# Sums of ternary weights put elsewhere on GpSimd's queue, four rows per partition, and a begin and a last store in parts

## The diff under test

It has four parts. GpSimd no longer starts `s_sum(11)` when the low halves of pair 6 are done, but waits until VectorE has made the first half of the rows of group 1 (`ln_step`); `s_sum(12)` goes behind that stage. Of the sums from down, quarters 6 and 7 leave the end of the first group, and each of the eight pairs of the second group gets one quarter, the last two standing behind them. Each partition holds four neighbouring rows (8 KB in main memory in one piece) instead of one row of each of four tiles. At the begin the last quarter of up's weights is loaded and summed in halves, a mask is moved behind two low parts, and TensorE gets nine extra products of constants around the first weight sum; at the end, the last group is stored in three parts.

```diff
@@ sync: rows per partition, loads and stores @@
+        out_p = out.rearrange("(g p c) d -> g p (c d)", p=P, c=CH)
...
-                u_v = u.rearrange("(t p) d -> p t d", p=P)
+                u_p = u.rearrange("(g p c) d -> g p (c d)", p=P, c=CH)
...
-                        def load(g, src, at):
-                            sp.dma_start(xa[:, slot(g), :, :], src[:, CH * at:CH * at + CH, :]).then_inc(x_in, 16)
+                        def of_group(g):
+                            return xa[:, slot(g), :, :].rearrange("p c d -> p (c d)")
+
+                        def load(g, src):
+                            sp.dma_start(of_group(g), src[g]).then_inc(x_in, 16)
+
+                        def load_next(g):
+                            sp.dma_start(xa[:, slot(g), :, :], out_v[:, 0:CH, :]).then_inc(x_in, 16)
 
                         def store(g):
                             sp.wait_ge(res_done, res_at(g, STEPS[-1]))
-                            sp.dma_start(out_v[:, CH * g:CH * g + CH, :], xa[:, slot(g), :, :]).then_inc(x_out, 16)
+                            if first or g:
+                                sp.dma_start(out_p[g], of_group(g)).then_inc(x_out, 16)
+                            else:
+                                sp.dma_start(out_v[:, 0:CH, :], xa[:, slot(0), :, :]).then_inc(x_out, 16)
+
+                        def store_last(g):
+                            at = STEPS[ORDER.index("P6")]
+                            sp.wait_ge(res_done, res_at(g, at - 2))
+                            sp.dma_start(out_p[g][:, 0:2 * D], xa[:, slot(g), 0:2, :].rearrange("p c d -> p (c d)"))\
+                              .then_inc(x_out, 16)
+                            for column, n in ((1, at), (0, STEPS[-1])):
+                                sp.wait_ge(res_done, res_at(g, n))
+                                cols = slice(HE * column, HE * (column + 1))
+                                sp.dma_start(out_p[g].rearrange("p (c d) -> p c d", c=CH)[:, 2:4, cols], xa[:, slot(g), 2:4, cols])\
+                                  .then_inc(x_out, 16)
...
-                                    sp.dma_start(raw_q(w, q), raws[w][0][:, q * 2048:(q + 1) * 2048])\
-                                      .then_inc(raw_in[4 * w + q], 16)
+                                    for a, b in ((0, 1024), (1024, 2048)) if (w, q) == (0, 3) else ((0, 2048),):
+                                        sp.dma_start(raw_q(w, q)[:, a:b], raws[w][0][:, q * 2048 + a:q * 2048 + b])\
+                                          .then_inc(raw_in[4 * w + q if a == 0 else 12], 16)
...
-                            store(g)
+                            if first or g < NG - 1:
+                                store(g)
+                            else:
+                                store_last(g)
@@ gpsimd: sums of the weights @@
+                                if p == HK - 2:
+                                    pool.wait_ge(ln_step, after(6))
-                                for i in {0: (0, 1), 1: (2, 3), 2: (4,), 3: (5, 6), 4: (7, 8), 5: (9, 10), 6: (11, 12)}.get(p, ()):
+                                for i in {0: (0, 1), 1: (2, 3), 2: (4,), 3: (5, 6), 4: (7, 8), 5: (9, 10), 6: (11,)}.get(p, ()):
                                     s_sum(i)
...
-                            for i in range(13, 16):
+                            for i in range(12, 16):
                                 s_sum(i)
-                            t_sums(5, 8)
+                            t_sums(5, 6)
...
                         def seven(g, ln, between=()):
                             for p in range(HK):
-                                for i in between[p:p + 1]:
+                                if between:
                                     pool.wait_ge(sum_step, after(4 * (HK * g + p) + 4))
-                                    t_sums(*i)
+                                    t_sums(between[p], between[p] + 1)
...
+                            if between:
+                                t_sums(between[-1] + 1, 16)
...
-                            seven(1, 3, ((8, 10), (10, 11), (11, 12), (12, 13), (13, 14), (14, 15), (15, 16)))
+                            seven(1, 3, range(6, 6 + HK))
@@ scalar and vector: sums of the absolute weights, begin @@
-                            abs_sum(0, 3, 1024)
+                            abs_sum(0, 3, 0, 512)
+                            abs_sum(0, 3, 1024, 1536)
...
-                            at = 4 if (w, q) != (0, 3) else 5
-                            nc.vector.tensor_reduce(wsum[:, w, at:at + 1], raw_q(w, q)[:, 1024:2048], AX.X, ALU.add,
-                                                    apply_absolute_value=True).then_inc(abs_half_done, 1)
+                            for n, (at, a, b) in enumerate({(0, 2): ((5, 1024, 2048),), (0, 3): ((6, 512, 1024), (7, 1536, 2048)),
+                                                            (1, 3): ((4, 1024, 2048),)}[w, q]):
+                                dve.wait_ge(raw_in[12 if n else 4 * w + q], 16)
+                                nc.vector.tensor_reduce(wsum[:, w, at:at + 1], raw_q(w, q)[:, a:b], AX.X, ALU.add,
+                                                        apply_absolute_value=True).then_inc(abs_half_done, 1)
...
                             weight_scale(0)
-                            for n in range(2):
-                                mask(n)
-                                combine(n)
+                            mask(0)
+                            combine(0)
                             low_part(2)
                             low_part(3)
+                            mask(1)
+                            combine(1)
@@ tensor: begin @@
+                            def keep_busy(n):
+                                for _ in range(n):
+                                    nc.tensor.matmul(up_ps[1][:, 0:P], ident[:, :], ones[:, :], start=True, stop=True)
+
                             for k in range(KD):
                                 transposes(0, k)
+                            keep_busy(2)
                             weight_sum(0)
+                            keep_busy(7)
```

More of the change, by code:

```diff
@@ L192, in ffn_part @@
                     raw_g = late[:, :]
-                    wsum = sb(ctx, "wsum", [P, 3, 6])
+                    wsum = sb(ctx, "wsum", [P, 3, 8])
                     total = sb(ctx, "total", [P, 3])
@@ L206, in ffn_part @@
                     xlo_done = sems(ctx, "xlo_done", 2)
-                    raw_in = sems(ctx, "raw_in", 12)
+                    raw_in = sems(ctx, "raw_in", 13)
                     abs_done = sem(ctx, "abs_done")
@@ L249, in ffn_part @@
                 OWN = range(5)
-                PARTIAL = (6, 5, 4)
+                PARTIAL = (8, 5, 4)
                 SILU_AT, HALF_AT = 5, (2, 9, 12)
@@ L409, in turn_sums @@
                                                        src.rearrange("p c o d -> p (c o d)")).then_inc(st_turned, 16)
-                        def load(g, src, at):
-                            sp.dma_start(xa[:, slot(g), :, :], src[:, CH * at:CH * at + CH, :]).then_inc(x_in, 16)
+                        def of_group(g):
[4 more added lines that the diff above has]
+                            sp.dma_start(xa[:, slot(g), :, :], out_v[:, 0:CH, :]).then_inc(x_in, 16)
                         def store(g):
                             sp.wait_ge(res_done, res_at(g, STEPS[-1]))
-                            sp.dma_start(out_v[:, CH * g:CH * g + CH, :], xa[:, slot(g), :, :]).then_inc(x_out, 16)
+                            if first or g:
[12 more added lines that the diff above has]
+                                  .then_inc(x_out, 16)
                         if first:
-                            load(0, u_v, 0)
+                            load(0, u_p)
                             for w in (0, 1, 2):
@@ L423, in _ @@
                                         sp.wait_ge(tr_done, after(KD))
-                                    sp.dma_start(raw_q(w, q), raws[w][0][:, q * 2048:(q + 1) * 2048])\
-                                      .then_inc(raw_in[4 * w + q], 16)
+                                    for a, b in ((0, 1024), (1024, 2048)) if (w, q) == (0, 3) else ((0, 2048),):
+                                        sp.dma_start(raw_q(w, q)[:, a:b], raws[w][0][:, q * 2048 + a:q * 2048 + b])\
+                                          .then_inc(raw_in[4 * w + q if a == 0 else 12], 16)
                             sp.wait_ge(x_in, 16)
-                            load(1, u_v, 1)
+                            load(1, u_p)
                             sp.wait_ge(tern_done, N_TERN)
-                            load(2, u_v, 2)
+                            load(2, u_p)
                         else:
-                            load(2, out_v, 2)
+                            load(2, out_p)
                             sp.wait_ge(chunks_out, 16 * CH * NG)
-                            load(1, out_v, 1)
+                            load(1, out_p)
```

(43 more changed lines are left out.)

## The computation

```python
def ternary_quant(w):
    scale = jnp.mean(jnp.abs(w)) + EPS
    q = jnp.clip(jnp.round(w / scale), -1.0, 1.0) * scale
    return w + jax.lax.stop_gradient(q - w)
...
def _L0_ffn_ref(x, W_up, W_gate, W_down):        # 512 -> 2048 -> 512
    wu, wg, wd = ternary_quant(W_up), ternary_quant(W_gate), ternary_quant(W_down)
    up = jnp.einsum('bsd,ed->bse', x, wu)
    gate = jnp.einsum('bsd,ed->bse', x, wg)
    return jnp.einsum('bse,de->bsd', _silu(up) * gate, wd)
...
x = L0_attn_u
x = x + 0.5 * _L0_ffn_ref(_layernorm(x), W_up, W_gate, W_down)
x = x + _L0_attn_ref(_layernorm(x), ...)          # a Mamba-2 block: projection, conv, scan, gate, projection
x = x + 0.5 * _L0_ffn_ref(_layernorm(x), W_up, W_gate, W_down)
```

## Baseline

| what | before |
|---|---|
| time, median of 3 runs | 1796.84 us (1793.09 to 1798.3) |
| profiled execution: time, span | 1796.78 us, 1795.0 us |
| TensorE matmul, busy | 1749.3 us (97%) |
| VectorE, ScalarE, GpSimd, busy | 1340.4, 943.1, 823.2 us |
| first matmul | at 12.82 us |
| end of the last matmul | at 1789.44 us |
| end of VectorE's last instruction | at 1790.23 us |

### Its profile

The page is one execution under the profiler, slowest core; times in us unless marked ns, Lnnn a source line. Parts: engine busy times, 40 slices in busy tenths (PEclk is TensorE's granted clock), DMA queues, the critical chain, the costliest instruction groups (busy, mean ns, idle before and its releaser), DMA issues. The chain is left out here.

```text
span 1795.0 us, 35730 instructions
## 1 busy us (share of the span) xinstructions
PE 1749.3 (97%) x13262; PEld 1287.3 (72%) x13262; DVE 1340.4 (75%) x2316; ACT 943.1 (53%) x1419; POOL 823.2 (46%) x565
## 2 busy tenths in 40 slices
PE   6999999999999989999999999999999999999998
PEld 3578888888888844444444444555888888888887
DVE  7978777787775748778777777557887777877665
ACT  7745647456474455435445535434557465474553
POOL 2856336254262426456456455636244362352533
PEclk9999999999999999999999999999999999999999
DMA  7032120211313031112112111111121311112100
GB/s 328 24 89 43 47 69 29 78 41 47 88 27 115 0 103 33 56 38 65 56 35 67 56 35 45 54 65 42 48 43 47 88 41 47 41 47 65 41 24 24
DMA packets 136028, 104.49 MB, mean 58 GB/s; under 512 B 103952, under 2 KB 103952, under 8 KB 134160
## 3 DMA queue, kind: packets, MB, share of 16 engines
q1 hardware_dynamic: 135952, 103.60, 19.1%
HBM read 49.59 MB, written 25.17 MB: 42 GB/s over the span
## 5 line engine op out<-in xcount | busy, mean ns | idle before, releaser
L474 POOL TENSOR_TENSOR f_hlo<-f_h,f_hhi 128x768 f16<-128x768 f32 x135 | 201.5, 1493 | 604.9 <-ACT f_hhi L651 576.0
L1225 PE MATMUL f_gate_ps<-spare 128*128 128x256 f16 x2688 | 329.7, 272 | 1.2 <-ACT f_gate_ps L719 1.2
L1149 PE MATMUL f_down_ps<-wd,f_hhi 128*128 128x256 fp8e4 x1440 | 318.5, 273 | 0.7 <-DVE xa L846 0.6
L1149 PE MATMUL f_down_ps<-wd,f_hlo 128*128 128x256 fp8e4 x1440 | 318.5, 273 | 0.0
L1225 PEld LDWEIGHTS f_gate_ps<-spare 128*128 128x128 fp8e4 x2688 | 254.8, 97 | 45.9 <-issue 2.2
L1225 PE MATMUL f_up_ps<-spare,wu 128*128 128x256 f16 x1792 | 229.9, 273 | 0.1
L1225 PEld LDWEIGHTS f_up_ps<-spare,wu 128*128 128x128 fp8e4 x1792 | 172.9, 98 | 23.0 <-issue 0.3
L846 DVE SCALAR_TENSOR_TENSOR xa<-f_down_ps,out_scale,xa 128x512 f32<-128x512 f32 x195 | 136.3, 742 | 59.5 <-PE f_down_ps L1149 59.2
L1597 POOL TENSOR_TENSOR s_am<-s_tri,s_al 128x512 f16<-128x512 f16 x128 | 153.1, 1225 | 6.1 <-DVE s_al L1857 6.1
L1149 PEld LDWEIGHTS f_down_ps<-wd,f_hhi 128*128 128x128 f16 x1440 | 140.9, 98 | 18.0 <-issue 1.8
L1149 PEld LDWEIGHTS f_down_ps<-wd,f_hlo 128*128 128x128 f16 x1440 | 140.9, 98 | 16.3
(11 more groups left out here) (230 smaller groups left out, 3298.9 us busy)
## 6 DMA issues: line engine op xcount, KB each, us to landing
res<-xa SPq DMA_DIRECT2D x16, 1024.0 KB, 4.3
xa<-res SPq DMA_DIRECT2D x16, 1024.0 KB, 5.3
xa<-in_u SPq DMA_DIRECT2D x8, 1024.0 KB, 5.2
xa<-res SPq DMA_DIRECT2D x32, 256.0 KB, 2.6
res<-xa SPq DMA_DIRECT2D x32, 256.0 KB, 2.0
spare<-in_w_up SPq DMA_DIRECT2D x4, 1024.0 KB, 10.5
late<-in_w_gate SPq DMA_DIRECT2D x4, 1024.0 KB, 18.1
late<-in_w_in SPq DMA_DIRECT2D x1, 2320.0 KB, 8.2
```

Source lines behind the costliest of these rows:

```text
L474: last = nc.gpsimd.tensor_tensor(hlo[:, p, a:b, :], src, hhi[:, p, a:b, :], ALU.subtract)
L1149: last = nc.tensor.matmul(at, part[:, p, kind, m * P:(m + 1) * P], wd[:, weight, p, :], start=(p == 0 and part is hhi and (m == 0 or name ...
L1225: last = nc.tensor.matmul(acc[:, j * HT:(j + 1) * HT], w[:, k, e * P:(e + 1) * P], xop[part][:, o, k, :, :], start=(fresh and (j, k, part) ...
```

## Measured

Run time stayed within half a per cent, down by 0.2%.

Over 20 runs of each, the changed kernel takes 1793.58 us (1791.27 to 1797.44) and the kernel before 1796.94 us (1793.09 to 1799.9): a ratio of 0.998, with a 95% interval of 0.9974 to 0.9986. So it is 3.4 us faster where 8.8 us were forecast, and lies just outside the end of the range that was nearest to no change. The profiled executions took 1793.89 us (span 1792.1) and 1796.78 us (span 1795.0); in all profiles of this study the time is the span and 1.8 us more.

The account below looks back on a forecast made before the run. The prediction took TensorE to bound the kernel (1749.3 of 1795.0 us busy) and summed 5.3 + 0.9 + 2.3 + 0.3 = 8.8 us of gain. It forecast 1788 us, between 1784 and 1793.

Parts of the forecast that it names:

- VectorE's row work at the end of the first group: End of the first group: with GpSimd held, VectorE about 4 us earlier, both TensorE waits go, clock stays up: 5.3 us gained.
- One quarter per pair: Second group: one quarter of down's sums per pair removes most of TensorE's wait, about 0.9 us gained.
- The two parts on GpSimd: First and second group: held sums at 5.3 us and spread quarters at 0.9 us, both entered in one sum.
- The last store in parts: End of the kernel: 1024 KB land in 4.3 us, 256 KB in 2.0, so about 2.3 us gained.
- At the begin extra products may hold the clock up: Begin, 20 to 25 us: clock held up, but first gate weights hold TensorE near 30.4 us; 0.3 us gained.
- The way to a slower kernel: Third group: GpSimd behind, VectorE's row work blocked later, TensorE waits some 6 us: 1802 us; slower by over 0.3%, chance 0.04.

## Looking back

### Why the prediction was wrong in its size

The changed kernel is faster, as forecast, but by 3.4 us (ratio 0.998, 0.9974 to 0.9986) and not by 8.8. It gains 4.4 us at the end of the first group, 2.2 us at the last store and 0.6 us or more at the begin. **The main cause of the shortfall is the second group of the first feed-forward block: the change was to gain 0.9 us there and loses 1.6**, 2.5 of the 5.4 us that are missing. It does so because it puts a quarter of down's weight sums, and with it a wait for VectorE, in front of the last pair's low halves, where the kernel before had neither. With that quarter put behind them and its wait dropped, TensorE's wait of 1.90 us there is gone, and the kernel took 1790.8 us beside 1797.48 us of the kernel before (0.9967, 0.9954 to 0.9979). In the first profiles of both kernels another 2.7 us are lost in a stretch that the forecast put at nothing, and their cause stays open (below).

- *VectorE's row work at the end of the first group was held by GpSimd's sums and should come 4 us earlier; 5.3 us were to be gained.* The mechanism was right, the size somewhat high. The row instruction fell from 6.14 to 2.23 us, TensorE's waits of 1.19 and 2.34 us became one of 0.90 us, and the clock, 0.66 from 95 to 100 us before, stayed at 1.00. That is 4.4 us; the 0.9 that are missing are the wait that is left. With the sums held back alone it took 76.9 us instead of 81.4 from the first gate product to the second group's first copy, so that part makes the gain. In the kernel before, the row instruction ended at 81.88 us, 0.3 us behind GpSimd's last sum; after, it ends at 77.39 us, 0.3 us behind GpSimd's low halves. It waits for GpSimd and is not merely slowed by it.
- The Trainium skill, page "GPSIMD Engine Reference", section 1, Specifications, says that GpSimd shares its interfaces to SBUF with VectorE and contends with VectorE instructions in a two-port mode or with two SBUF inputs. The trace agrees as to the contention: up to 5.6 us on an instruction that took 0.54 us elsewhere, and, with the sums held back alone, 0.9 us on a sum of two inputs that took 0.42 us elsewhere. Whether the first of them, which has one input, ran in a two-port mode, no row shows.
- *One quarter per pair removes most of the second group's wait, 0.9 us.* This is the step that failed. TensorE's waits at the first pairs did shrink (0.92 and 0.30 us before, 0.24 us after; 2.03, 1.17 and 0.29 us with the sums held back and the quarters left where they were). But spreading the quarters over eight pairs and not seven gives the eighth pair one too. TensorE's first product behind the pairs waits for that pair's low halves, and they start at 162.03 us instead of 159.64 with the quarter put behind: GpSimd stood 1.49 us until VectorE had summed the pair, and then worked 1.10 us on the quarter. This made TensorE's wait of 1.90 us. From ScalarE's first copy of the group to VectorE's first sum behind the pairs it took 56.9 us before, 58.6 after, and 56.5 with the quarter put behind. So the spread quarters without the last pair's gain 0.4 us, and the last pair's costs 2.1. The forecast counted waits that would go and did not follow GpSimd to the last pair.
- *The two parts on GpSimd were added up as if each brought its own.* Held back alone, the sums brought nothing in the time (1798.18 us beside 1797.48 us). The quarters from down, left where they were, then ran while VectorE summed the first pair's hidden numbers, for which TensorE waited 2.03 us, and stood ahead of that pair's low halves, behind which it waited 1.17 us.
- *The last store in parts gains 2.3 us.* Right: from VectorE's end to the end of the span it takes 2.57 us instead of 4.77, and with this part alone the kernel before took 1794.58 us beside 1797.64 us (0.9983, 0.9974 to 0.9993).
- *At the begin extra products may hold the clock up, but the first gate weights hold TensorE again near 30.4 us, so 0.3 us are gained.* The gain was larger, and the reading was wrong: in the kernel before TensorE has no idle time ahead of its first gate product at 30.45 us. It was late because the first sixteen products with up's weights took 5.34 us (6.05 in a second profile); in the changed kernel they take 1.89 and 1.90 us, eight each. TensorE is then held for 0.77 us at 26.82 us by VectorE's sums of gate's weights. The first gate product comes at 29.84 and 30.01 us in two profiles of the changed kernel and at 30.45 and 31.27 us in two of the kernel before, 0.6 and 1.3 us earlier. VectorE starts on the first load at 5.74 instead of 6.46 us. Which of the edits at the begin, the extra products or the others, brings how much was not tried.
- *The way to a slower kernel, GpSimd running behind so that VectorE is blocked again, later, and TensorE waits some 6 us,* did come with the sums held back alone: three of VectorE's sums took 1.07 to 1.31 us instead of some 0.42, and TensorE waited 2.03 us. In the changed kernel TensorE waited at the second group's last pair, for 1.9 us and not 6.

In the first profiles of both kernels these terms add up to -0.6 - 4.4 + 1.6 - 2.2 = -5.6 us, and the spans differ by 2.9 us. The rest is lost at one stretch, the end of the state-space block, which no part of the change touches. In the second profiles nothing is lost there, and the spans differ by 5.6 us. The 3.4 us between the medians lie between the two. The stretch took 107.5 and 108.0 us in two executions of the kernel before, and 110.1 and 108.0 us in two of the changed kernel. TensorE has idle times there of up to 2.7 us, and its granted clock falls to its lower level, 1.2 GHz, behind some of them: at 1110 and at 1140 us in both profiles of the kernel before, at 1190 us in one of the changed kernel and at 1110 us in the other. The number of falls does not give the length: two falls went with 107.5 us and one with 110.1. Of the 2.1 us between the two executions of the changed kernel, 1.7 are the fall at 1190 us, since ScalarE's `f_h` behind it waits 10.32 us instead of 8.64. TensorE had stood 2.18 and 2.19 us ahead of it, with the clock at 0.66 behind the one and at 1.00 behind the other.

The page "TensorE: Matmul & The Clock Gate" of the Trainium skill, Part 1, says that one and the same kernel can run a different number of matmuls at the low clock from run to run; it says so of a kernel's start. The two profiles of the changed kernel show the same late in a kernel (17 and 25 matmuls from 1190 to 1195 us).

Whether the start of that stretch decides how long it takes, or chance, stays open. Moving it some 1.8 us later, with idle transposes on TensorE, left the time at 1793.6 us (0.998, 0.9971 to 0.9989), which leans towards the start time, and two profiles in which it starts at 1092.07 and 1092.12 us agree in length (107.98 and 108.00 us); but lengths do not follow the start in order (107.5 us with a start at 1086.1, 108.0 at 1088.6, 111.0 at 1090.1), and one or two profiles per kernel do not tell them apart.

### What to carry to other kernels

When small work is spread over a loop on a side engine, follow that engine to the last turn: what stands in front of the last turn's output, the waits that it brings included, is paid by whoever waits for the whole loop, and one more turn than before can cost more than the spreading brings (here 2.1 us against 0.4). Two changes to one engine's queue are not to be added up; take each alone, since one can move the wait that the other removes. What ends the program is the cheapest place to look: the last transfer is on the path in full, and here splitting it gave 2.2 us of a whole gain of 3.4.

### What the runs showed of the hardware

A VectorE instruction from SBUF to SBUF (128x512, f32, one input) that takes 0.54 us when GpSimd is idle (85.46 us in the changed kernel) took 6.14 us and ended 0.3 us behind a run of GpSimd instructions; a neighbour from SBUF to PSUM took 0.81 us while the same run was going on (75.03 us in the kernel before). A stage that no edit touched took 107.5 to 111.0 us in eight profiles, up to 3.5 us apart, as much as the whole measured gain. In two executions of the same kernel TensorE stood 2.18 and 2.19 us at the same place of that stage, and its next eight products took 2.86 us in the one, with a granted clock of 0.66, and 1.89 us in the other, with 1.00.
